# Another order for the first stage and the routing rounds of an attention and mixture-of-experts kernel, with two powers in one operation

## The chip, the cores and the metric

The kernel runs on one core of one Trainium2 chip. The metric is device time in microseconds of one execution. Its engines each execute their own list of instructions strictly in the order written, and meet only at semaphores: TensorE (PE in the profile; its weight loads are PEld), VectorE (DVE), ScalarE (ACT), GpSimd (POOL) and SyncE (SP, which here issues DMAs).

## What is computed

The reference, cut to what matters (x is 2 x 2048 x 128, 16 heads of 8, 8 experts, top 2, hidden size 256):

```python
x = x + layernorm(attention(layernorm(x)))        # attention without softmax, then a mixer
x = x + layernorm(ffn(layernorm(x)))

# attention, per batch and head
proj = x @ proj_n;  pm = proj @ metric_n
dots = pm @ proj.T; nudged = dots @ proj
out  = concat(nudged) @ mixer_w.T + mixer_b

# ffn
logits = xt @ gate_w.T
_, idx = top_k(logits + beta, 2)
probs  = sigmoid(logits[idx])
out    = sum over the two experts of probs * down(silu(gate(xt)) * up(xt))
       + shared_down(silu(shared_gate(xt)) * shared_up(xt))
```

## The kernel before

There is no softmax, so the attention of a batch is one 128 x 128 matrix A: S = xn.T xn over the batch, then a chain of four small products (`link`), each copied out of PSUM by ScalarE (`gram_copy`, `chain_copy`, `LT_copy`, with `head_blocks` on VectorE), and then each row block times A. The 4096 rows are 32 tiles of 128, taken four at a time: 8 steps, four per batch.

**First stage.** Per step: `stats1` (DVE, mean and variance), `ln1` (POOL, the power -0.5 and the shift), `normalise` (ACT, line 521), `gram` (PE, lines 914 and 920: the sum S and the transposes), `xnT_copy` (DVE, line 686). When a batch's S is complete its chain runs (`link`, PE line 926). `weights` transposes the weights once they have landed.

**Routing rounds.** Per step i: `attention(i)` (PE, 946 and 950) into bank 0; `squares(i)` (ACT, 551); `variance2(i)` (DVE, 719); a power on POOL (`power2`, 459); `residual(i)` (DVE, 726 to 739: x1, its mean and variance); a second power (`power3`, 464); `normalise(i)` (DVE, 745); `rows_T(i)` (PE, 982); `xT_copy(i)` (ACT, 558); `logits(i)` (PE, 989); `choose(i)` (DVE, 756 to 773: the top two and their weights, with `tanh` on ACT, 563); `prefix(i)` (PE, 996 and 998); `places(i)` (DVE, 778 to 791: where each row goes in its expert's region, and the running `carry`); eight scatters on POOL (468) that write the rows to the experts' regions in DRAM.

Beside this runs the shared expert: `shared(i, a)` for the halves a = 0 and 1 (PE, 1011: gate and up product, into banks 4 and 5 for a = 0, banks 6 and 7 for a = 1); `silu(i, a)` (ACT, 573); `hidden(i, a)` (DVE, 797: silu times up, which reads the up bank and ends the use of the pair); `shared_down(i)` (PE, 1021); `ysh_copy(i)` (ACT, 577). The two bank pairs are single, so `shared(i, a)` waits for `hidden(i-1, a)`:

```python
after(pe, hid_done, (i - 1) * MC + a + 1)        # in shared(i, a); MC is 2
```

Between them ScalarE and VectorE prepare the weights of expert i: `high(i)` (581), `centre_down(i, ..)` (586 and 591), `low(i)` (DVE, 801).

**The end of the rounds.** After the last `places`, DVE makes `pad_row` and the tables (`make_tables`, 812 to 829), SP writes eight blocks of empty rows (355), and when those and all scatters have landed it loads the first rows of the expert loop, which TensorE transposes first (line 1047). The expert loop (72 slots) and the closing sum follow; apart from the names of two buffers in the closing sum, the change does not touch them.

What sets the order is only the code: the loop over i in each engine's program, written out by hand.

Of the kernel before, what the change touches and what calls it, by code (L numbers as in the profile page):

```python
# [28 lines left out]
def build_sandwich(nc, x, proj, halves, diag, mixer_w, mixer_b, gate_w, beta,  # L29
# [25 lines left out]
    with ExitStack() as ctx:  # L55
# [34 lines left out]
        mhalf = sb("mhalf", [P, G])  # L90
# [31 lines left out]
        vpe2 = [sb(f"vpe2_{u}", [P, G]) for u in range(2)]  # L122
        rstd2 = [sb(f"rstd2_{u}", [P, G]) for u in range(2)]
        st3 = [sb(f"st3_{u}", [P, G, 6]) for u in range(2)]
        mv3 = [sb(f"mv3_{u}", [P, G, 2]) for u in range(2)]
        vpe3 = [sb(f"vpe3_{u}", [P, G]) for u in range(2)]
        rstd3 = [sb(f"rstd3_{u}", [P, G]) for u in range(2)]
# [64 lines left out]
        attn_ps = bank[0]  # L192
        ysh_ps = bank[1]
        xT_ps = bank[2]
# [45 lines left out]
        rstd2_done = sem("rstd2_done")  # L240
# [4 lines left out]
        rstd3_done = sem("rstd3_done")  # L245
# [145 lines left out]
        def _(gp):  # L391
# [33 lines left out]
            def ln1(s):  # L425
# [3 lines left out]
                link(nc.gpsimd.tensor_tensor(rstd1[:, s, :], vpe1[:, s, :], mhalf[:], ALU.pow))  # L429
# [26 lines left out]
            def power2(i):  # L456
                gp.wait_ge(vpe2_done, i + 1)
                after(gp, x1_done, (i - 1) * G)
                nc.gpsimd.tensor_tensor(rstd2[i % 2][:], vpe2[i % 2][:], mhalf[:], ALU.pow).then_inc(rstd2_done, 1)

            def power3(i):
                gp.wait_ge(vpe3_done, i + 1)
                after(gp, xt_done, (i - 1) * G)
                nc.gpsimd.tensor_tensor(rstd3[i % 2][:], vpe3[i % 2][:], mhalf[:], ALU.pow).then_inc(rstd3_done, 1)

            def scatter(i, first, last):
                for n in range(first, last):
# [4 lines left out]
            power2(0)  # L472
            rest_of_constants()
            power3(0)
            power2(1)
            power3(1)
            for i in range(STEPS):
                gp.wait_ge(src_x_done, i + 1)
                gp.wait_ge(src_done, i + 1)
                scatter(i, 0, 1)  # L480
                if 0 < i < STEPS - 1:
                    power3(i + 1)
                scatter(i, 1, 5)
                if i + 2 < STEPS:
                    power2(i + 2)
                scatter(i, 5, 8)
# [11 lines left out]
            for n in range(STEPS):  # L498
# [3 lines left out]
                nc.gpsimd.tensor_scalar(vpe2[u][:], sumsq[u][:], 1.0 / P, EPS, ALU.mult, ALU.add).then_inc(ln4_c, 1)  # L502
                gp.wait_ge(ln4_c, 2 * n + 1)
                nc.gpsimd.tensor_tensor(rstd2[u][:], vpe2[u][:], mhalf[:], ALU.pow).then_inc(ln4_c, 1)

        @block.scalar
        def _(act):
# [6 lines left out]
            nc.scalar.activation(table_in[:], mhalf[:], ACT.Silu)  # L514
# [11 lines left out]
            def weights():  # L526
# [3 lines left out]
                nc.scalar.activation(gwT[:], gwT_ps, ACT.Copy).then_inc(prep_sb, 1)  # L530
                nc.scalar.activation(ones_r[:], ones_row[:], ACT.Copy)
# [15 lines left out]
            def squares(i):  # L547
                act.wait_ge(attn_mm, i + 1)
                after(act, vpe2_done, i - 1)
                for n in range(G):  # L550
                    last = nc.scalar.activation(junk[i % 2][:, n, :], attn_ps[:, n * P:(n + 1) * P], ACT.Square,  # L551
                                                accum_out=sumsq[i % 2][:, n:n + 1])
# [42 lines left out]
            for s in range(QS):  # L595
                normalise(s, 0, G)
                if s == 1:
                    weights()
            gram_copy(0)
            normalise(4, 0, 2)  # L600
            chain_copy(0, 1, T1)
            normalise(4, 2, G)
            LT_copy()
            normalise(5, 0, 2)
            chain_copy(0, 3, R_sb)
            normalise(5, 2, G)
            chain_copy(0, 4, A_sb)
            normalise(6, 0, G)
            squares(0)
            normalise(7, 0, G)  # L610
            squares(1)
            gram_copy(1)
            chain_copy(1, 1, T1)
            act.wait_ge(shared_in, 48)
            centre_down(E, 0)
            chain_copy(1, 3, R_sb)
            chain_copy(1, 4, A_sb)
# [525 lines left out]
```

## Time and profile before

| | us |
|---|---|
| median of 3 runs | 333.26 (332.44 to 334.88) |
| the profiled execution | 329.63 |
| its span | 327.7 |
| TensorE busy | 247.8 (76% of the span) |
| TensorE weight loads | 178.0 |
| POOL busy | 178.5 |
| VectorE busy | 167.5 |
| ScalarE busy | 136.3 |

Busy times are sums over the whole span, in which stages with different limits follow one another. The profiled execution is the one from which all rows below come. A chain of waits lists, in order of time, the work that released the next piece, back from the last instruction. "Issue" in it is time in which the profile shows no wait. The granted clock is that of TensorE, 1.00 for its full 2.4 GHz and 0.50 for 1.2 GHz.

### The profile page before, as it was taken

To read this page: it belongs to the slowest core of one execution; us is meant where nothing else is said; L and a number is where in the kernel's file an instruction comes from. 1 tells how busy PE (TensorE), PEld (TensorE's weight loads), DVE (VectorE), ACT (ScalarE), POOL (GpSimd) and SP (SyncE) were. 2 spreads that over 40 slices of the span, in tenths; PEclk is the share of its full clock that TensorE was granted. 3 is DMA by queue.
4 is the path that set the end of the run, shared out by engine and by line. 5 is a ranking of instruction groups with operands and counts; after the bars stand their busy time and mean duration, and the time that the engine had idled before them with its cause. 6 is when DMAs were issued, how large, how long until landed. Compare 5 with 4: busy or idle time off the path is not lost.

```text
span 327.7 us, 5882 instructions
## 1 busy us (share of the span) xinstructions
PE 247.8 (76%) x1281; PEld 178.0 (54%) x1282; DVE 167.5 (51%) x707; ACT 136.3 (42%) x502; POOL 178.5 (54%) x225
## 2 busy tenths in 40 slices
PE   0667686969669696790599998998899978878740
PEld 0556553546345553550478777776687757763210
DVE  4174564646665565763135455445455545540591
ACT  2546425252552535420435454545454435530460
POOL 7255326587775778777006455554545555562390
PEclk9999769697896978967569999999999999999795
DMA  7790000111111101122222222222222222103951
GB/s 207 235 264 4 8 0 33 43 35 41 41 43 34 42 33 41 44 66 90 58 59 75 77 72 73 73 78 70 74 74 65 63 69 72 53 32 129 357 217 67
DMA packets 28342, 26.33 MB, mean 80 GB/s; under 512 B 7047, under 2 KB 22164, under 8 KB 28321
## 3 DMA queue, kind: packets, MB, share of 16 engines
q1 hardware_dynamic: 21456, 17.41, 17.7%
q0 software_dynamic: 4352, 8.53, 7.8%
q10 hardware_dynamic: 2512, 0.14, 0.5%
q8 instruction: 9, 0.15, 0.2%
q14 instruction: 13, 0.10, 0.1%
HBM read 14.84 MB, written 11.75 MB: 81 GB/s over the span
## 4 chain that ended last, share of the span: by engine, by line
PE 62%; ACT 8%; issue 8%; DVE 4%; another core or an unknown queue 4%; DMA 4%; POOL 4%; ACTq 1%; POOLq 0%; SPq 0%; DVEq 0%
PE bank L1011 14%; PE bank L1090 9%; PE bank L1072 7%; PE bank L1070 5%; PE bank L1021 4%; PE bank L1082 4%; PE bank L1071 4%; PE bank L989 3%; PE bank L950 2%; PE bank L1047 2%; PE bank L914 2%; DMA beta_bc<-in_L_ffn_beta 2%; ACT work L551 2%; DMA xnT<-expert_results 2%
## 5 line engine op out<-in xcount | busy, mean ns | idle before, releaser
L491 POOL DMA_INDIRECT expert_results<-eo,rowt x72 | 70.7, 983 | 71.8 <-DVE eo L875 44.9
L468 POOL DMA_INDIRECT expert_rows<-src,slot x64 | 63.5, 991 | 27.1 <-issue 18.5
L867 DVE TENSOR_TENSOR work<-work,bank 128x256 f32<-128x256 f32 x72 | 30.3, 420 | 42.1 <-ACT work L648 19.8
L648 ACT ACTIVATE work<-bank 128x256 f32<-128x256 f32 x72 | 27.7, 385 | 57.3 <-PE bank L1072 43.0
L1090 PE MATMUL bank<-down,work 128*128 x288 | 46.3, 283 | 5.2 <-DVE eo L875 4.0
L1011 PE MATMUL bank<-xT,gu_f 128*128 128x512 f32 x64 | 47.6, 887 | 0.0
L1090 PEld LDWEIGHTS bank<-down,work 128*128 128x128 f32 x288 | 37.7, 191 | 9.1 <-issue 7.7
L1070 PE MATMUL bank<-gu_hi,rh 128*128 x72 | 35.6, 494 | 2.4 <-DVE rl L859 1.4
L875 DVE TENSOR_SCALAR eo<-bank,rowt 128x128 f32<-128x128 f32 x72 | 24.9, 346 | 23.2 <-PE bank L1090 16.9
L1082 PE MATMUL bank<-ident,work 128*128 128x128 f32 x144 | 28.5, 280 | 6.3 <-DVE work L867 3.8
L655 ACT ACTIVATE work<-bank 128x256 f32<-128x256 f32 x72 | 28.1, 390 | 11.3 <-PE bank L1082 10.0
L1072 PE MATMUL bank<-gu_hi,rl 128*128 x72 | 29.2, 405 | 0.0
L1071 PE MATMUL bank<-gu_lo,rh 128*128 x72 | 28.9, 402 | 0.0
L1082 PEld LDWEIGHTS bank<-ident,work 128*128 128x128 f32 x144 | 17.6, 142 | 16.6 <-DVE work L867 6.2
L989 PE MATMUL bank<-gwT,xT 128*128 128x8 f32 x64 | 11.2, 302 | 20.0 <-ACT xT L558 13.8
L1021 PE MATMUL bank<-down,hT 128*128 128x128 f32 x128 | 17.4, 294 | 9.9 <-ACT ysh L577 9.9
L1021 PEld LDWEIGHTS bank<-down,hT 128*128 128x128 f32 x128 | 17.1, 209 | 13.5 <-issue 13.5
L573 ACT ACTIVATE silT<-bank 128x512 f32<-128x512 f32 x16 | 9.6, 597 | 34.0 <-PE bank L1011 25.0
L1011 PEld LDWEIGHTS bank<-xT,gu_f 128*128 128x128 f32 x64 | 16.1, 279 | 13.1 <-issue 13.1
L859 DVE TENSOR_TENSOR rl<-bank,rh 128x128 fp32r<-128x128 f32 x72 | 20.4, 285 | 4.6 <-ACT rh L641 4.4
L989 PEld LDWEIGHTS bank<-gwT,xT 128*128 128x128 f32 x64 | 10.4, 248 | 21.8 <-ACT xT L558 15.1
L1047 PE MATMUL bank<-ident,rowt 128*128 128x128 f32 x72 | 20.1, 282 | 0.7 <-ACT ysh L577 0.7
(154 smaller groups left out, 424.1 us busy)
## 6 DMA issues: line engine op xcount, KB each, us to landing
rowt<-expert_rows SPq DMA_DIRECT2D x72, 66.0 KB
X<-n_L_attn_in_sequence_bwc SPq DMA_DIRECT2D x8, 256.0 KB, 5.4
X<-expert_results SPq DMA_DIRECT2D x8, 256.0 KB, 5.0
xnT<-expert_results SPq DMA_DIRECT2D x8, 256.0 KB, 6.2
out<-X SPq DMA_DIRECT2D x8, 256.0 KB, 2.5
expert_results<-eo,rowt POOLq DMA_INDIRECT x72
gu_f<-in_L_ffn_gate_proj_w SPq DMA_DIRECT2D x1, 1024.0 KB, 5.9
gu_f<-in_L_ffn_up_proj_w SPq DMA_DIRECT2D x1, 1024.0 KB, 8.7
```

Of the source, the lines that this page charges most:

```text
L468: nc.gpsimd.indirect_dma_start(rows_d, bass.IndirectOffsetOnAxis(ap=slot[i % SRC][:, n // TOPK, n % TOPK:n % TOPK + 1], axis=0), src[i % S ...
L491: nc.gpsimd.indirect_dma_start(res_d, bass.IndirectOffsetOnAxis(ap=rowt[v][:, P:P + 1].bitcast(U32), axis=0), eo[v][:], None, bounds_check ...
L655: nc.scalar.activation(hidT[w].rearrange("p a t -> p (a t)"), hidT_ps[w], ACT.Copy).then_inc(hidT_done, 1)
L867: nc.vector.tensor_tensor(hid[v % 2], sgate[v % 2], gu_ps[v % 2][:, M:2 * M], ALU.mult).then_inc(slot_hid, 1)
L989: last = mm(lg_ps[:, n, :], xT[i % 2][:, n * P:(n + 1) * P], gwT[:], start=True, stop=True)
L1011: last = mm(part[:, :], gu_f[:, E, at:at + P], xT[i % 2][:], start=True, stop=True)
L1021: last = mm(ysh_ps[:, n * P:(n + 1) * P], hT[i % 2][:, a, n * P:(n + 1) * P], down[:, E, a, :], start=a == 0, stop=a == MC - 1)
L1070: mm(gu_ps[u][:, :], hi, gu_hi[:, e, :], start=True, stop=False)
L1071: mm(gu_ps[u][:, :], hi, gu_lo[:, e, :], start=False, stop=False)
L1072: mm(gu_ps[u][:, :], lo, gu_hi[:, e, :], start=False, stop=True).then_inc(slot_mm, 1)
L1082: last = nc.tensor.transpose(hidT_ps[w][:, a * P:(a + 1) * P], hid[w][:, a * P:(a + 1) * P], ident[:])
L1090: last = mm(y_ps[u], hidT[u][:, a, :], down[:, e, a, :], start=a == 0, stop=a == MC - 1)
```

## The change

In a round:

- VectorE: `residual(i+1)` comes before `choose(i)` instead of at the round's end; `hidden(i-1, 0)` comes behind `choose(i)`; `variance2(i+2)` and then `hidden(i-1, 1)` and `low(i-1)` come behind `places(i)`.
- TensorE: `attention(i+2)` comes between `prefix(i)` and `shared(i, 1)`; `shared_down(i-1)` closes the round.
- ScalarE: `second_rows` before `tanh`, and `squares(i+2)` between the two `silu`.
- POOL: one operation `powers(i)` of 128x8 takes the second power of step i and the first of step i+1 together, ahead of the eight scatters, which are no longer split.

In the first stage, `weights` comes behind two grams on PE and behind four normalisings on ACT, the first chain runs with one normalising in between, attention 1 has bank 1, and gram 7, attention 2 and the second batch's chain move into round 0. `centre_down` of the shared expert and a few others move with them.

The diff, cut:

```diff
-            def power2(i):
...
-            def power3(i):
...
+            def powers(i):
+                u, lo, hi = i % 2, 0 if i >= 0 else 1, 2 if i + 1 < STEPS else 1
+                after(gp, vpe3_done, i + 1)
+                if i + 1 < STEPS:
+                    gp.wait_ge(vpe2_done, i + 2)
+                after(gp, xt_done, (i - 1) * G)
+                after(gp, x1_done, i * G)
+                nc.gpsimd.tensor_tensor(rstd[u][:, lo:hi, :], vpe[u][:, lo:hi, :], mhalf[:, lo:hi, :],
+                                        ALU.pow).then_inc(powers_done, 1)
...
             for i in range(STEPS):
+                if i + 1 < STEPS:
+                    powers(i + 1)
                 gp.wait_ge(src_x_done, i + 1)
                 gp.wait_ge(src_done, i + 1)
...
+                scatter(i)
...
+        attn_ps = [bank[1] if i == 1 else bank[0] for i in range(STEPS)]
...
             for i in range(STEPS + 1):
                 if i < STEPS:
                     xT_copy(i)
+                    second_rows(i)
+                    if i == 0:
+                        normalise(7, 0, G)
                     tanh(i)
...
-                    second_rows(i)
                     silu(i, 0)
...
+                    elif i + 2 < STEPS:
+                        squares(i + 2)
                     silu(i, 1)
...
                 if i < STEPS:
                     normalise(i)
                 if i + 1 < STEPS:
-                    variance2(i + 1)
+                    residual(i + 1)
...
-                if i > 0:
-                    for a in range(MC):
-                        hidden(i - 1, a)
-                    low(i - 1)
...
                 if i < STEPS:
                     choose(i)
...
+                if i > 0 and i < STEPS:
+                    hidden(i - 1, 0)
+                if i < STEPS:
                     places(i)
+                if i + 2 < STEPS:
+                    variance2(i + 2)
                 if i == STEPS - 1:
                     make_tables()
-                if i > 0 and i + 1 < STEPS:
-                    residual(i + 1)
+                if i > 0:
+                    if i == STEPS:
+                        hidden(i - 1, 0)
+                    hidden(i - 1, 1)
+                    low(i - 1)
...
+            rows_T(0)
+            logits(0)
+            gram(7)
+            attention(2)
+            pe.wait_ge(route_consts, 1)
+            prefix(0)
+            link(1, 1, S_sb[1][:], Wf)
+            shared(0, 0)
+            link(1, 2, Wf, T1[1][:])
+            link(1, 3, Gm[1][:], mixT[:])
+            link(1, 4, LT[:], R_sb[1][:])
+            shared(0, 1)
+            for i in range(1, STEPS):
+                rows_T(i)
+                logits(i)
+                shared(i, 0)
+                prefix(i)
                 if i + 2 < STEPS:
                     attention(i + 2)
+                shared(i, 1)
+                shared_down(i - 1)
+            shared_down(STEPS - 1)
```

How the instructions then stand. First VectorE in round 2, from the rows that end step 1's work to the logits' first use and beyond; `hT` is `hidden`, `lgb` begins `choose`, `place` begins `places`. Before:

```order
L719 TENSOR_SCALAR vpe_1<-sumsq 128x4 [waits rstd2_done,sumsq_done]
L797 TENSOR_TENSOR hT<-silT,bank 128x512 [waits silu_done] x2
L801 TENSOR_TENSOR gu_lo<-gu_f,gu_hi 128x512 [waits gu_hi_done]
L756 TENSOR_TENSOR lgb<-bank,beta_bc 128x32 [waits logits_mm]
L759 MAX mx<-lgb 128x8 [waits lgb_done]
```

And of the change, the same round from the end of `choose` on:

```order
L768 TENSOR_REDUCE weight<-picked 128x8 [waits prob_c]
L792 TENSOR_TENSOR hT<-silT,bank 128x512 [waits silu_done]
L773 TENSOR_TENSOR place<-bank,carry 128x32 [waits prefix_mm]
L776 TENSOR_SCALAR src<-weight 128x8 [waits prob_c]
L779 TENSOR_TENSOR picked<-chosen,place 128x64 [waits place_c]
L781 COPY src<-ids 128x8
L785 TENSOR_REDUCE slot<-picked 128x8 [waits place_c]
L786 TENSOR_TENSOR carry<-carry,bank 128x8
L714 TENSOR_SCALAR vpe<-sumsq 128x4 [waits powers_done,sumsq_done,place_c]
L792 TENSOR_TENSOR hT<-silT,bank 128x512 [waits silu_done]
L796 TENSOR_TENSOR gu_lo<-gu_f,gu_hi 128x512 [waits gu_hi_done]
```

Both `hT` rows stood ahead of `lgb`; now one stands behind `choose`, the other behind `places` and `vpe`. Second, TensorE in round 2, from the logits (their second row) on; line 1011 is gate and up of a half, 998 the end of prefix. Before:

```order
L989 MATMUL bank<-gwT,xT 128x8 x3
L1011 MATMUL bank<-xT,gu_f 128x512 [waits hid_done]
L1011 MATMUL bank<-xT,gu_f 128x512
L996 MATMUL bank<-mask,below 128x40 [waits th_done,mask_done]
...
L998 MATMUL bank<-mask,ones_b 128x8
L1011 MATMUL bank<-xT,gu_f 128x512 [waits hid_done]
L1011 MATMUL bank<-xT,gu_f 128x512
L1021 MATMUL bank<-down,hT 128x128 [waits ysh_done,hid_done]
L1021 MATMUL bank<-down,hT 128x128 x7
L946 MATMUL bank<-bias_hi,ones_r 128x512 [waits x1_done,xnT_done,chain_sb1]
L946 MATMUL bank<-bias_lo,ones_r 128x512
L950 MATMUL bank<-A_sb,xnT 128x128 x4
```

And of the change:

```order
L989 MATMUL bank<-gwT,xT 128x8 x3
L1011 MATMUL bank<-xT,gu_f 128x512 [waits hid_done]
L1011 MATMUL bank<-xT,gu_f 128x512
L996 MATMUL bank<-mask,below 128x40 [waits th_done,mask_done]
...
L998 MATMUL bank<-mask,ones_b 128x8
L951 MATMUL bank<-bias_hi,ones_r 128x512 [waits x1_done,xnT_done,chain_sb1]
L951 MATMUL bank<-bias_lo,ones_r 128x512
L955 MATMUL bank<-A_sb,xnT 128x128 x4
L1011 MATMUL bank<-xT,gu_f 128x512 [waits hid_done]
L1011 MATMUL bank<-xT,gu_f 128x512
L1022 MATMUL bank<-down,hT 128x128 [waits ysh_done,hid_done]
L1022 MATMUL bank<-down,hT 128x128 x7
```

The attention of two steps ahead moved from the round's end to between prefix and the second half; the waits of the two halves are the same as before.

## Rows read from the trace of the kernel before

**Rows 1.** The page's head: span of the profiled execution, number of instructions.

```profile
span 327.7 us, 5882 instructions
```

**Rows 2.** Chain of waits, one round: start us, us, engine and line.

```profile
113.41 1.06 PE bank L989 x8
114.47 3.19 PE bank L1011 x4
...
117.79 2.08 PE bank L1011 x4
119.87 1.78 PE bank L1021 x16
121.65 0.66 PE bank L946 x2
122.31 1.10 PE bank L950 x8
...
123.44 1.14 ACT work L551 x8
...
126.93 1.06 PE bank L989 x8
```

**Rows 3.** Timeline of VectorE, same round: start us, us, line, out<-in, count, idle before.

```profile
111.17 1.28 DVE L797 TENSOR_TENSOR hT<-silT,bank 128x512 f32<-128x512 f32 x2
...
114.51 0.19 DVE L756 TENSOR_TENSOR lgb<-bank,beta_bc 128x32 f32<-128x32 f32 x1 [1.45 <-PE bank L989]
...
116.44 0.22 DVE L773 TENSOR_REDUCE weight<-picked 128x8 f32<-128x64 f32 x1
```

**Rows 4.** One round as a window: busy us by engine, granted clock, DMA share, GB/s.

```profile
98.80:113.40 14.60, 11.66 (x51) 7.61 (x51) 8.36 (x44) 5.92 (x21) 9.01 (x10) 0.80 0.11 38
```

**Rows 5.** Chain of waits, TensorE pieces of other rounds and of the end.

```profile
43.31 1.88 PE bank L989 x8
...
56.58 1.75 PE bank L989 x8
...
98.80 1.87 PE bank L989 x8
100.67 3.61 PE bank L1011 x4
...
138.16 1.45 PE bank L989 x8
...
157.99 3.77 PE bank L1021 x16
```

**Rows 6.** Timeline of ScalarE, from the ysh copy to xT_copy.

```profile
135.21 0.60 ACT L577 ACTIVATE ysh<-bank 128x512 f32<-128x512 f32 x1 [1.19 <-PE bank L1021]
...
137.54 0.57 ACT L558 ACTIVATE xT<-bank 128x512 f32<-128x512 f32 x1
```

**Rows 7.** Timeline of POOL, one power of a round.

```profile
107.73 1.04 POOL L464 TENSOR_TENSOR rstd<-vpe,mhalf 128x4 f32<-128x4 f32 x1 [0.84 <-DVE vpe L739]
```

**Rows 8.** Timeline of the first stage: normalising on ScalarE, one residual on VectorE.

```profile
7.16 3.18 ACT L521 ACTIVATE hT<-X,shift,rstd 128x128 f32<-128x128 f32 x8
...
18.83 1.65 ACT L521 ACTIVATE hT<-X,shift,rstd 128x128 f32<-128x128 f32 x4 [3.55 <-POOL shift L430]
...
33.45 1.13 DVE L726 SCALAR_TENSOR_TENSOR x<-bank,rstd,X 128x128 f32<-128x128 f32 x4 [1.12 <-POOL rstd L459]
...
35.67 0.17 DVE L739 TENSOR_SCALAR vpe<-mv 128x4 f32<-128x4 f32 x1
```

**Rows 9.** End of the rounds: VectorE's timeline, then the chain of waits.

```profile
143.39 0.19 DVE L778 TENSOR_TENSOR place<-bank,carry 128x32 f32<-128x32 f32 x1 [1.58 <-issue]
...
144.01 0.15 DVE L791 TENSOR_TENSOR carry<-carry,bank 128x8 f32<-128x8 f32 x1
...
146.93 10.29 another core or an unknown queue
...
162.43 0.49 PE bank L1047
```

More of the change, by code:

```diff
@@ L596, in _ @@
                 normalise(s, 0, G)
-                if s == 1:
-                    weights()
+            weights()
             gram_copy(0)
-            normalise(4, 0, 2)
+            bias_copy()
             chain_copy(0, 1, T1)
-            normalise(4, 2, G)
             LT_copy()
-            normalise(5, 0, 2)
+            normalise(4, 0, 1)
             chain_copy(0, 3, R_sb)
-            normalise(5, 2, G)
             chain_copy(0, 4, A_sb)
+            normalise(4, 1, G)
+            squares(0)
+            squares(1)
+            normalise(5, 0, G)
             normalise(6, 0, G)
[L609 to L617, printed above, removed]
             for i in range(STEPS + 1):
@@ L692, in head_blocks @@
                                         ALU.mult).then_inc(chain_sb[b], 1)
-            stats1(0)
-            stats1(1)
-            stats1(2)
+            for n in range(QS):
+                stats1(n)
             xnT_copy(0)
-            stats1(3)
+            stats1(4)
             xnT_copy(1)
+            stats1(5)
+            xnT_copy(2)
+            dve.wait_ge(metric_ready, 2)
+            dve.wait_ge(ubigT_mm, 1)
+            nc.vector.tensor_tensor(metric[:], ubigT_ps, udiag[:], ALU.add).then_inc(metric_ready, 1)
+            xnT_copy(3)
             dve.wait_ge(bias_ready, 1)
@@ L832, in _ @@
             residual(0)
-            xnT_copy(6)
-            xnT_copy(7)
-            head_blocks(1)
+            variance2(1)
+            xnT_copy(4)
+            xnT_copy(5)
             for i in range(STEPS + 1):
@@ L943, in attention @@
                 pe.wait_ge(xnT_done, i + 1)
-                after(pe, x1_done, i * G)
+                if i >= 2:
+                    pe.wait_ge(x1_done, (1 if i == 2 else i) * G)
                 for part in (bias_hi, bias_lo):
-                    mm(attn_ps[:, :], ones_r[:], part[:].rearrange("a i c -> a (i c)"), start=part is bias_hi,
+                    mm(attn_ps[i][:, :], ones_r[:], part[:].rearrange("a i c -> a (i c)"), start=part is bias_hi,
                        stop=False, skip_group_check=True)
@@ L949, in attention @@
                     at = (i % QS * G + n) * P
-                    last = mm(attn_ps[:, n * P:(n + 1) * P], xnT[:, b, at:at + P], A_sb[b][:], start=False, stop=True,
+                    last = mm(attn_ps[i][:, n * P:(n + 1) * P], xnT[:, b, at:at + P], A_sb[b][:], start=False, stop=True,
                               skip_group_check=True)
                 last.then_inc(attn_mm, 1)
-            weights()
             gram(0)
             gram(1)
+            weights()
             gram(2)
@@ L1023, in shared_down @@
                 last.then_inc(ysh_mm, 1)
-            for i in range(STEPS + 1):
-                if i < STEPS:
-                    rows_T(i)
-                    logits(i)
-                    shared(i, 0)
-                    if i == 0:
-                        pe.wait_ge(route_consts, 1)
-                    prefix(i)
-                    shared(i, 1)
-                if i > 0:
-                    shared_down(i - 1)
+            rows_T(0)
[15 more added lines that the diff above has]
+                prefix(i)
                 if i + 2 < STEPS:
                     attention(i + 2)
+                shared(i, 1)
+                shared_down(i - 1)
+            shared_down(STEPS - 1)
             pe.wait_ge(ysh_done, STEPS)
```

109 lines of the change are left out of this document (45 added, 64 removed).

## The prediction

> **What bounds the kernel now.** I read first the span [rows 1]: 327.7 us, in an execution of 329.63 us, so 1.9 us lie around it. The runs shown have a median of 333.26 us, 3.6 us above that execution; my sums are made on 329.63, and I add the 3.6 at the end. Of the span only the first 162 us concern us: the changed code ends where the expert loop begins with its first row transpose [rows 9]. Second, the chain of waits over one routing round [rows 2]. Logits begin at 113.41 and again at 126.93, so a round takes 13.52 us, and nearly all of it is TensorE in its own order (logits, gate and up of half 0, of half 1, down, attention two steps ahead: 10.0 us) followed by ScalarE in its own order (squares, high, centre_down, xT_copy: 3.45 us). VectorE does not appear, because its `hidden` work of the step before was finished at 112.45 [rows 3], ahead of these logits. Third, the granted clock: 0.80 over a round [rows 4], so part of each round runs at half clock (1.2 of 2.4 GHz). Behind the idle 3 us of a round the first gate and up group took 3.19 to 3.61 us, the second 2.08 [rows 2, 5]. At half clock logits took 1.87 us instead of 1.06, and the down product 3.77 instead of 1.78 [rows 2, 5].
>
> **The change in a round.** The number of instructions hardly changes; what changes is who stands behind whom. Follow VectorE in the order rows: `hidden(i-1,0)`, which empties banks 4 and 5, now stands behind `choose(i)`, and `hidden(i-1,1)`, which empties banks 6 and 7, behind `places(i)` and `variance2(i+2)`. TensorE's `shared(i,a)` overwrites just these banks and still waits for `hid_done` of `hidden(i-1,a)`. Two waits arise that the trace of before does not have.
>
> Wait A: TensorE does logits(i), then stands at `shared(i,0)` until `choose(i)` has used those logits and `hidden(i-1,0)` has run: 2.15 us from the start of lgb to the end of weight, plus 0.64 (half of 1.28) [rows 3]. Prefix, attention and all else on TensorE queue behind it.
>
> Wait B: `shared(i,1)` now stands behind attention(i+2), and waits for `hidden(i-1,1)`, thus for squares(i+2) (1.14) [rows 2], variance2 (0.17, as the vpe row) [rows 8] and `hidden` (0.64). `shared_down(i-1)` queues behind it, then on ScalarE ysh_copy, high, centre_down and xT_copy(i+1), without which the next logits cannot begin.
>
> So a round is now one closed ring. From the end of variance2, in us, with bounds where the clock decides:
> hidden 0.64; shared half 1, 2.08 to 3.61, I take 3.0; shared_down 1.78 to 3.77, I take 2.5; ysh_copy to the end of xT_copy 2.90 (135.21 to 138.11) [rows 6]; logits 1.06 to 1.87, I take 1.5; choose 2.15; hidden 0.64; shared half 0, 2.08 to 3.61, I take 3.4; prefix 0.13 (117.66, where the first group ends, to 117.79); attention 0.66 + 1.10 = 1.76 [rows 2], no row at half clock, so at most the double 3.52, I take 2.2; squares 1.14; variance2 0.17; five hand-overs of 0.03 to 0.05 (123.41 to 123.44 in [rows 2]; 138.11 to 138.16 in [rows 5, 6]), 0.2.
> Sum: 16.7 at full clock, 24.3 at half, 20.6 as taken. Against 13.52 that is +7.0 us (+3.2 to +10.8).
>
> Why in between: every stretch of matmuls now follows an idle time of 2 to 3 us and is only 4 to 7 us long. In the trace a group behind such an idle time ran near half clock (3.19, 3.61) [rows 2, 5], so half 0 gets 3.4; what came later in a stretch was mostly full again, so attention stays nearer its 1.76. Half 1 and the down product follow the shorter wait B and lie in the middle.
>
> I weigh one rule here. The Trainium skill, Perfetto Trace Analysis, section Optimizing Tensor Performance, says that independent matmul groups should rotate through PSUM banks, so that the emptying of one overlaps the matmuls of the next. The kernel does rotate (half 0 in 4 and 5, half 1 in 6 and 7), and by that rule neither wait would exist: the round would be the old ring less squares, and the sum the gain named as the first rival. The order rows speak against it, since the emptying instruction stands behind work that needs a later matmul of the same queue.
>
> **The round's other parts.** The two powers: before, two operations of 128x4, 1.04 us each [rows 7]; now one of 128x8. No row has it; between 1.04 (nothing for the width) and 2.08 (double), I take 1.5, being unable to tell. The rest of SP's and POOL's queues does not change: eight scatters and one power per round. The power now waits for variance2, but normalise(i+1) and rows_T(i+1) need it only by the time xT_copy runs, about 8 us later in the ring (0.64 + 3.0 + 2.5 + 2.3); 2.08, plus four normalising operations, fit under that. So it costs nothing in the ring. The same cover hides x1 of the next step ahead of the choice: residual(i+1) lasts 2.39 us (33.45 to 35.84) [rows 8], and VectorE would otherwise idle. If the cover went, each would cost its own length per round. Squares(i+2) moved before silu(i,1) is no saving, since it is now in the ring through wait B.
>
> **The start.** Before, S waited for the fourth batch of xn (ready at 20.48) [rows 8], because stats1(3) stood behind xnT_copy(0) and that behind weights(). Now normalising 2 and 3 follow 0 and 1 directly on ScalarE from 10.34 (7.16 + 3.18); at 1.65 us each [rows 8] xn(3) is there at 13.6, 6.9 us earlier, and the first chain no longer has grams 4 and 5 between its links, so its last copy comes at about 20. Two normalisings, two grams and xnT_copy(5) then stand ahead of normalise(0); I get logits(0) at about 33 against 43.31 [rows 5]. But this is spent in round 0: gram(7), attention(2), squares(2), the four links of the second chain, shared(0,0) between them, power, normalise(1) and residual(2) (2.39) ahead of head_blocks(1), then shared(0,1), which waits for A_sb of the second chain, silu, centre_down twice, high and xT_copy(1) follow one another, some 23 us (21 to 24) in place of 13.27. Logits(1) come at about 56 (54.6 to 57.2) against 56.58 [rows 5]: -0.6 us (-2.0 to +0.6).
>
> **The end.** Logits(6) to logits(7) has no attention, squares and variance2 any more (2.2 + 1.14 + 0.17 + 0.05), but places (0.77, from 143.39 to 144.16) [rows 9] in their stead: 17.8 against 11.23 (126.93 to 138.16) [rows 2, 5], +6.5 (+3.2 to +9.0). From logits(7) to the end of carry: 1.5 + 2.15 + 0.64 + 3.4 + 0.13 + 0.77 + 0.1 = 8.7 against 6.0 (138.16 to 144.16) [rows 5, 9], +2.7 (+0.9 to +3.3). From there to the first row transpose it took 18.3 us (144.16 to 162.43) [rows 9]: SP's pad writes, POOL's last eight scatters and the first row load, a chain that is unchanged. TensorE's own end (hidden(6,1) now behind the tables, shared(7,1), two down products, two ysh copies) comes to about 18.5 us after carry, so it just fits: +0.2, taken as nothing. Before, the ysh copy in that end was released 10.29 us late by something the profile does not name [rows 9]; it lay beside SP's chain, and a release at the same moment would now find the down product only just done.
>
> **Sum.** -0.6 + 5 x 7.0 + 6.5 + 2.7 = +43.6 us: 329.63 + 43.6 = 373.2, with the 3.6 between that execution and the median 376.8; I say 376. All at full clock: -2.0 + 16.0 + 3.2 + 0.9 = +18.1, 351 by the median. All at half: +0.6 + 54 + 9 + 3.3 = +67, 400.
>
> **Rivals.** First, the other side: the banks are emptied in time and waits A and B are not seen. Then a round is 13.52 less the 1.14 of squares, now beside shared half 1: -0.6 - 6 x 1.14 = -7.4, 326 us by the median. It decides if `hidden(i-1,0)` ends before logits(i) do; against it stands that VectorE executes its list in order and `choose(i)` reads these logits. Chance 0.03, with a further 0.02 that waits smaller than I think just balance the gains and the time stays where it was.
>
> Second, full clock: a ring of 16.7 us and 351 us. For it speaks a second group of 2.08 us [rows 2]; against it that each stretch is now shorter than in a round that already had 0.80. Chance 0.08.
>
> Third, half clock throughout: a ring of 24.3 us and 400 us. For it, 3.77 us for a down product after an idle time of 10 us [rows 5]; against it, stretches of 7 us, in which the trace mostly regained full clock. Chance 0.19. The Trainium skill, TensorE: Matmul & The Clock Gate, section Part 1, says "the default state is throttled, and activity releases the throttle"; with the idle shares of this ring that leans towards this third rival, not the second.
>
> **How the numbers follow.** My forecast, the mixed ring, has the remaining 0.68. It spans rings of about 18.5 to 22.5 us, 364 to 389. The range 356 to 396 leaves out the first rival, most of the second and part of the third, about 2 in 10. About 1% is what a measurement of this kernel can tell from no change. Faster by over 1%: 0.03; within 1%: 0.02; slower by over 1%: 0.95.
>
> **What would show it.** In the profile after: logits about 20.6 us apart; before each first gate and up group of a round a TensorE idle time of some 3 us ended by VectorE's hT; a second of about 2 us before half 1; granted clock under 0.8 in the rounds; logits(0) near 33 and logits(1) near 56; a power of 128x8 between 1.04 and 2.08 us; 18 us from carry to the first row transpose. I am wrong if half 0 starts right behind logits, or if the rounds are not the longer part.

## The result, and the profile after

The changed kernel takes 375.57 us (median of ten runs, 369.17 to 379.71) against 330.37 us for the kernel before (ten runs, 324.89 to 334.88): a ratio of 1.137, with an interval of 1.125 to 1.150. Ratios and intervals, here and below, compare only the faster executions of each kernel (those within 1.5% of its fastest, of two states), so they need not be the quotient of the medians. Forecast were 376 us in a range of 356 to 396, and slower. So the total is met; whether the steps are met too is another question, taken up below. The execution profiled took 374.12 us, of which this is the span, to be held against [rows 1]:

```profile
span 372.4 us, 5870 instructions
```

The span is 44.7 us longer (372.4 - 327.7). Where the 44.7 us lie is read from the starts of the logits and of the first row transpose:

| stretch | before, us | after, us | difference | forecast |
|---|---|---|---|---|
| start to logits(1) | 56.58 | 58.37 | +1.8 | -0.6 |
| logits(1) to logits(6), five rounds | 70.35 | 106.11 | +35.8 | +35 |
| logits(6) to logits(7) | 11.23 | 16.15 | +4.9 | +6.5 |
| logits(7) to the end of carry | 6.0 | 8.6 | +2.6 | +2.7 |
| carry to the first row transpose | 18.3 | 15.6 | -2.6 | 0 |
| from there to the end | 165.3 | 167.5 | +2.2 | 0 |

One round as the chain of waits of the changed kernel gives it (start us, us, what), in answer to [rows 2]:

```profile
103.06 1.06 PE bank L989 x8
104.12 3.43 issue
107.55 3.78 PE bank L1011 x4
...
111.45 0.70 PE bank L951 x2
...
112.28 2.24 issue
...
115.36 3.44 PE bank L1011 x4
118.80 1.78 PE bank L1022 x16
120.58 0.44 PE bank L982 x4
121.02 2.55 issue
123.57 1.06 PE bank L989 x8
```

In [rows 2] half 0 followed the logits without a gap and half 1 followed half 0 after the short prefix. Now TensorE stands twice: 3.43 us behind the logits (wait A; 2.84 to 3.45 in the rounds of this execution) and again behind the attention (wait B, 2.12 us idle in the timeline below; the 2.24 us of "issue" in the chain are the rest of the attention and ScalarE's squares). The 2.55 us behind `rows_T` are ScalarE's ysh_copy to xT_copy and existed before.

Who ends the two waits is in the timeline (start us, us, engine, line, out<-in, count, and in brackets the idle time before and what ended it), in answer to [rows 3, 7]:

```profile
104.75 0.19 DVE L751 TENSOR_TENSOR lgb<-bank,beta_bc 128x32 f32<-128x32 f32 x1 [5.31 <-PE bank L989]
...
106.82 0.68 DVE L792 TENSOR_TENSOR hT<-silT,bank 128x512 f32<-128x512 f32 x1
...
114.62 0.69 DVE L792 TENSOR_TENSOR hT<-silT,bank 128x512 f32<-128x512 f32 x1
114.83 1.67 POOL L463 TENSOR_TENSOR rstd<-vpe,mhalf 128x8 f32<-128x8 f32 x1 [8.70 <-issue]
115.36 3.44 PE L1011 MATMUL bank<-xT,gu_f 128*128 128x512 f32 x4 [2.12 <-DVE hT L792]
```

VectorE goes through `choose` (from lgb on) and only then `hidden(i-1,0)`, whose end at 107.50 lets half 0 go at 107.55. The second `hT` ends at 115.31 and lets half 1 go at 115.36. Both are the waits that the order rows of the two kernels foretold. The joined power (1.67 us) starts behind `vpe` and ends at 116.50, while TensorE is in half 1.

Over the whole span the cost has one line on the page (busy us and mean ns, then idle time before and what ended most of it). Before and after:

```profile
L1011 PE MATMUL bank<-xT,gu_f 128*128 128x512 f32 x64 | 47.6, 887 | 0.0
...
L1011 PE MATMUL bank<-xT,gu_f 128*128 128x512 f32 x64 | 56.4, 1034 | 40.5 <-DVE hT L792 30.3
```

That is 40.5 us of idle time, where there was none, and 8.8 us of longer matmuls. The profile has 30.3 us of it ended by `hT`; most of the rest are waits A that it calls "issue", as the one of 3.43 us. The round as a window (us, busy us by engine in the order TensorE, its weight loads, VectorE, ScalarE, POOL, then granted clock, DMA share and GB/s), against [rows 4]:

```profile
103.06:123.57 20.51, 12.41 (x51) 7.47 (x51) 8.13 (x44) 5.92 (x22) 9.48 (x10) 0.75 0.08 28
```

TensorE is at work for 12.4 of 20.5 us, where it was 11.7 of 14.6, and at a granted clock of 0.75, where it was 0.80. Over all five rounds the clock is 0.70, where it was 0.83.

### The profile page after: what moved, and what is told of

The parts are those of the page before. It is cut to its first block, busy times and chain, and to the rows that moved or that the text cites. A ratio compares the mean times of both kernels' runs of the same rounds, so it can differ in the third digit from the quotient of the medians.

```text
span 372.4 us, 5870 instructions
## 1 busy us (share of the span) xinstructions
PE 262.4 (70%) x1281; PEld 184.6 (50%) x1282; DVE 166.3 (45%) x707; ACT 136.7 (37%) x502; POOL 175.0 (47%) x218
## 3 DMA queue, kind: packets, MB, share of 16 engines
q1 hardware_dynamic: 21456, 17.41, 15.6%
## 4 chain that ended last, share of the span: by engine, by line
PE 53%; issue 21%; DVE 9%; ACT 6%; POOL 4%; DMA 3%; ACTq 1%; SPq 1%; POOLq 0%; DVEq 0%; another core or an unknown queue 0%
PE bank L1011 11%; PE bank L1082 8%; PE bank L1100 8%; PE bank L1092 5%; PE bank L1080 4%; PE bank L1081 4%; PE bank L1022 3%; DMA xnT<-expert_results 2%; PE bank L917 2%; DVE hT L792 2%; PE bank L1057 2%; DVE work L870 2%; PE bank L989 1%; ACT work L647 1%; POOL expert_rows L468 1%
## 5 line engine op out<-in xcount | busy, mean ns | idle before, releaser
L1011 PE MATMUL bank<-xT,gu_f 128*128 128x512 f32 x64 | 56.4, 1034 | 40.5 <-DVE hT L792 30.3
L1011 PEld LDWEIGHTS bank<-xT,gu_f 128*128 128x128 f32 x64 | 18.4, 317 | 58.6 <-DVE hT L792 31.9
L463 POOL TENSOR_TENSOR rstd<-vpe,mhalf 128x8 f32<-128x8 f32 (+1 forms) x9 | 13.7, 1524 | 69.1 <-issue 52.7
L1092 PEld LDWEIGHTS bank<-ident,work 128*128 128x128 f32 x144 | 17.1, 141 | 21.3 <-DVE work L870 11.1
L989 PE MATMUL bank<-gwT,xT 128*128 128x8 f32 x64 | 10.1, 285 | 20.0 <-ACT xT L554 12.3
L751 DVE TENSOR_TENSOR lgb<-bank,beta_bc 128x32 f32<-128x32 f32 x8 | 1.5, 191 | 45.9 <-PE bank L989 32.2
L1022 PEld LDWEIGHTS bank<-down,hT 128*128 128x128 f32 x128 | 18.3, 220 | 6.8 <-issue 6.8
L862 DVE TENSOR_TENSOR rl<-bank,rh 128x128 fp32r<-128x128 f32 x72 | 20.4, 284 | 2.9 <-ACT rh L640 2.8
L917 PE MATMUL bank<-hT 128*128 128x128 f32 x64 | 11.9, 345 | 12.6 <-ACT hT L515 12.6
```

Source lines behind the costliest of these rows:

```text
L1011: last = mm(part[:, :], gu_f[:, E, at:at + P], xT[i % 2][:], start=True, stop=True)
L1022: last = mm(ysh_ps[:, n * P:(n + 1) * P], hT[i % 2][:, a, n * P:(n + 1) * P], down[:, E, a, :], start=a == 0, stop=a == MC - 1)
L1092: last = nc.tensor.transpose(hidT_ps[w][:, a * P:(a + 1) * P], hid[w][:, a * P:(a + 1) * P], ident[:])
```

## The experiments

Ratios are to the kernel before on the same chip: 330.8 us for the first four experiments, 328.5 for the next four, 332.4 for the last two. These are three chips, and the changed kernel was not run on them again, so totals set against it, or against an experiment of another group, go across chips. A single run has no interval; the kernel before itself spreads by some 10 us, so of a single run the length of a round says more than the total. Rounds are the mean over logits(1) to logits(6) of the profiled execution, 14.07 us before and 21.22 after, and the clock is the one granted in that stretch.

| kernel | us | ratio to before | round, us | clock over five rounds |
|---|---|---|---|---|
| before | 330.4 | 1 | 14.1 | 0.83 |
| after | 375.6 | 1.137 | 21.2 | 0.70 |
| 1 both `hidden` ahead of the choice | 335.4 | 1.027 | 14.5 | 0.79 |
| 2 `hidden` of half 0 alone | 368.4 | single run | 20.2 | 0.60 |
| 3 `hidden` of half 1 behind that of half 0 | 349.8 | single run | 17.2 | 0.75 |
| 4 before, both `hidden` behind the choice | 346.4 | single run | 17.4 | 0.78 |
| 5 both waits filled with matmuls | 366.1 | single run | 18.8 | 0.86 |
| 6 two powers apart again | 373.2 | single run | 21.1 | 0.71 |
| 7 as 1, and two powers apart | 331.1 | 1.000 | 13.7 | 0.81 |
| 8 before, `xT_copy` ahead | 322.1 | 0.981 | 12.3 | 0.89 |
| 9 as 2, and wait B filled | 345.6 | single run | 16.2 | 0.84 |
| 10 as 5, fewer in wait A | 349.3 | single run | 17.3 | 0.89 |

**1. Both waits undone.** The theory is that the late place of the two `hidden` costs nearly all; the rival that the rest of the new order does.

```diff
+                if i > 0:
+                    hidden(i - 1, 0)
+                    hidden(i - 1, 1)
+                    low(i - 1)
                 if i < STEPS:
                     choose(i)
...
-                if i > 0 and i < STEPS:
-                    hidden(i - 1, 0)
...
-                    hidden(i - 1, 1)
-                    low(i - 1)
```

> The changed kernel, but hidden(i-1,0), hidden(i-1,1) and low(i-1) stand ahead of choose(i) on VectorE, as before the change; all else as changed. Theory (the two waits of TensorE for hidden make the loss): both waits go, a round falls from 20.5 us to 12.5 to 13.5, the tail gains some 2 us, and the time comes to about 326 us (322 to 332). Rival (the place of attention, squares or the joined power makes the loss): rounds stay at 18 us or more, 355 to 375 us.

Measured: 335.38 us (331.27 to 337.59), ratio 1.027 (1.013 to 1.041). The rounds are back at 14.5 us, so some 40 of the 45 us hang on the place of these lines. The 326 us expected (322 to 332) and the rounds of 12.5 to 13.5 us were not reached; a round of its chain of waits says what is in the way:

```profile
93.39 2.99 issue
...
96.39 1.68 POOL rstd L463
...
98.10 1.29 DVE src L740 x4
...
99.80 0.60 ACT xT L554
...
100.45 1.26 PE bank L986 x8
```

(Line numbers on TensorE's side are lower by 3: 986 is the logits.) POOL stands 2.99 us ahead of the joined power, and `normalise` (`src`, 740), a row transpose, `xT_copy` and the logits follow it one by one. The power lies in the path here; that it costs time there, experiment 7 tests. Not all of the 2.99 us is explained: in this round ScalarE's squares, which the power waits for through `vpe`, begin at 94.85, some 2.0 us behind the modelled end of the attention (91.73 + 1.16), and in two other rounds some 1.2 us behind it.

**2. Wait A alone undone.** If the waits just add up, 3.4 us a round come back.

```diff
+                if i > 0 and i < STEPS:
+                    hidden(i - 1, 0)
                 if i < STEPS:
                     choose(i)
...
-                if i > 0 and i < STEPS:
-                    hidden(i - 1, 0)
```

> The changed kernel, but hidden(i-1,0) alone stands ahead of choose(i). Theory: wait A goes (the 3.4 us idle between logits and the first gate and up group), wait B stays; a round falls to about 17.1 us, the time to 345 to 350 us. If the waits only replace one another, a round stays near 20 us.

Measured: 368.43 us, a miss by some 20. One round in its chain of waits, and the same round as a window:

```profile
100.35 1.87 PE bank L989 x8
102.22 3.61 PE bank L1011 x4
...
106.78 3.60 issue
...
111.23 3.78 PE bank L1011 x4
115.01 2.83 PE bank L1022 x16
```

```profile
100.35:120.83 20.48, 15.81 (x52) 10.29 (x52) 8.12 (x44) 5.92 (x22) 9.50 (x10) 0.58 0.08 28
```

Wait A is gone, half 0 starts right behind the logits, and the round is as long as in the changed kernel, 20.48 against 20.51 us (over five rounds 20.2 against 21.2). TensorE is busy for 15.81 us instead of 12.41 with the same work: it gives back 3.40 of the 3.43 us, at a granted clock of 0.58 instead of 0.75. Logits take 1.87 instead of 1.06, the down product 2.83 instead of 1.78, half 1 3.78 instead of 3.44, and the 3.60 us of "issue" hold an attention of slower matmuls too.

**3. Wait B alone undone.**

```diff
                 if i > 0 and i < STEPS:
                     hidden(i - 1, 0)
+                    hidden(i - 1, 1)
...
-                    hidden(i - 1, 1)
+                        hidden(i - 1, 1)
```

(The last line now stands under the branch for `i == STEPS`.)

> The changed kernel, but hidden(i-1,1) stands right behind hidden(i-1,0), ahead of places(i) and variance2(i+2). Theory: wait B goes (2.1 us between attention and the second gate and up group), wait A stays; a round falls to about 18.4 us, the time to about 360 us. If the waits only replace one another, a round stays near 20 us.

Measured: 349.81 us, better than the 360 expected: 4.0 us a round, where wait B alone is 2.1. Half 1 follows the attention without a gap and is faster at once (one round in the timeline of TensorE; its line 1012 is gate and up):

```profile
96.39 3.78 PE L1012 MATMUL bank<-xT,gu_f 128*128 128x512 f32 x4 [2.91 <-DVE hT L792]
...
102.21 1.88 PE L1012 MATMUL bank<-xT,gu_f 128*128 128x512 f32 x4
```

Half 0, behind the wait that stayed, is at 3.78 us; half 1, with none ahead, at 1.88 instead of 3.44 (2.77 in the round after). In 2 and 3 one wait each was taken away; once next to nothing came back, once nearly twice the wait. So the two are not independent costs, and the clock is what joins them. That was argued at this point, not shown; experiments 5, 9 and 10 test it.

**4. The late `hidden` in the kernel before.** The other direction: only the place of the two `hidden` and `low` is changed in the kernel before, so that wait A alone arises.

```diff
+                if i < STEPS:
+                    choose(i)
                 if i > 0:
...
                 if i < STEPS:
-                    choose(i)
                     places(i)
```

> The kernel before, with one edit: hidden(i-1,0), hidden(i-1,1) and low(i-1) stand behind choose(i) instead of ahead of it. Theory: wait A alone arises, logits are followed by 3.4 us of idle TensorE, a round grows from 13.5 to about 17.4 us and the time to 354 to 358 us. Rival (the loss needs the other moves of the change): the time stays within 1% of before.

Measured: 346.37 us, 16 us above the kernel before; the expectation was 8 to 12 us higher. Its chain of waits (1012 is gate and up):

```profile
108.15 2.84 issue
110.99 3.78 PE bank L1012 x4
...
114.89 2.28 PE bank L1012 x4
```

The wait is 2.84 us: hand-over, 2.15 for `choose` and 0.65 for `hidden`, as worked out in the prediction, and half 0 behind it is at 3.78. The five rounds give 17 us (5 x 3.4), about the whole difference. From logits(2) on each took 17.1 to 17.3 us. The total was expected too high since the expectation counted from 13.5 us a round where the mean before is 14.07, since logits(1) came 2.4 us earlier (54.17), and since the end is shorter by 3.2: 15.1 us from pad_row to the first row transpose (164.87 to 179.97), nearer to the changed kernel's than to the 18.3 of before.

**5. The waits kept, but filled.** Six unread matmuls are put behind the logits and four behind the attention, into the bank of the row transposes when nothing in it is needed any more. The waits stay; TensorE just does not stand still in them.

```diff
+            def filler(n):
+                for _ in range(n):
+                    mm(xT_ps[:, 0:256], ident[:], gu_f[:, E, 0:256], start=True, stop=True)
...
                 logits(i)
+                filler(6)
                 shared(i, 0)
...
                     attention(i + 2)
+                    filler(4)
                 shared(i, 1)
```

> The changed kernel, with matmuls that nobody reads put into the two waits (six of 128x256 behind logits(i), four behind attention(i+2), into the idle bank 2), so that TensorE hardly idles there. Theory (of a round's 20.5 us some 3.5 are the half clock that idle TensorE brings; the waits for hidden themselves stay): both gate and up groups fall from 3.78 and 3.44 us to about 1.9, a round to about 16.7 to 17.2 us, the time to 348 to 354 us with added work. Rival (the clock is not what sets these groups): groups unchanged, rounds of 20.5 us or more, 374 us or more.

Measured: 366.1 us, less gained than expected. The timeline of TensorE shows that the mechanism holds and that the dose was wrong (line 1028 is the filler):

```profile
99.75 4.51 PE L1028 MATMUL bank<-gu_f,ident 128*128 128x256 f32 x12
104.10 1.88 PE L1011 MATMUL bank<-xT,gu_f 128*128 128x512 f32 x4
...
109.95 1.99 PE L1011 MATMUL bank<-xT,gu_f 128*128 128x512 f32 x4 [0.39 <-DVE hT L792]
```

Both groups fell, from 3.78 to 1.88 and from 3.44 to 1.99 us, but the six fillers need 4.51 us and half 0 now waits for them instead of `hidden`. This left it to a further run with fewer fillers, number 10.

**6. The two powers apart**, as before, in the changed kernel: the lines `powers(i)` replaced by `power2` and `power3` of the kernel before, with the scatters split again.

> The changed kernel, but with the two powers of a round as two operations of 128x4 on POOL, the one of residual(i+2) in the middle of the scatters, as before the change. Theory (the joined power of 1.64 to 1.68 us is covered by the ring of the waits): rounds stay at 20.5 us, the time at 372 to 377 us. Rival (the joined power is late and part of the ring): rounds fall by 1 us or more, under 368 us.

Measured: 373.23 us, as expected, and rounds of 21.1. The joined power is no part of the ring in the changed kernel, as the prediction said.

**7. Both waits undone and the powers apart**, the edits of 1 and 6 together.

> As e1_both_back (hidden and low ahead of choose), and the two powers as two operations on POOL. Theory: without the waits the joined power is in the ring (power, normalise, transpose, logits, attention, squares, variance2, power), since normalise(i+1) has to wait for variance2(i+2); split, a round falls from the 14.65 us of e1_both_back to about 13.3 us and the time from 335 to about 327 us. Rival (the joined power costs nothing there either, TensorE and its clock bound): rounds of 14 us or more, 331 to 336 us.

Measured: 331.1 us (326.28 to 334.23), ratio 1.000 (0.994 to 1.006). The time lies among those of the rival (331 to 336), the rounds of 13.7 us between the 13.3 expected and the rival's 14. Against experiment 1, on another chip, the ratio falls by 0.027, some 9 us (4 to 14 by the two intervals), and in the two profiled executions a round falls by 0.8 us, so with the waits gone the joined power costs about 1 us a round (0.8 by the rounds, 1.3 if the 9 us are spread over seven). With the late `hidden` and the joined power both taken back, all that is left of the change (the order of the first stage, x1 ahead of the choice, the attention between the halves, squares ahead) is together worth nothing that can be measured.

**8. A version that beats both.** In the kernel before, the idle time ahead of the logits is ScalarE's order: `xT_copy(i+1)` stood behind `high(i)` and `centre_down(i)` for step i, which no one waits for so early.

```diff
-                if i < STEPS:
-                    xT_copy(i)
+                if i == 0:
+                    xT_copy(0)
...
                 if i + 2 < STEPS:
                     squares(i + 2)
+                if i + 1 < STEPS:
+                    xT_copy(i + 1)
                 if i < STEPS:
```

> The kernel before, with xT_copy(i+1) on ScalarE ahead of high(i) and centre_down(i). Theory (in the round before the change the next logits wait 3.1 us, 1.8 of them for the weight preparation of ScalarE): the round falls from 13.5 to about 12.6 us, where POOL's 8 scatters and 2 powers bind, and the time by 5 to 7 us, to about 324 us. Rival (the clock takes it back): within 1% of before.

Measured: 322.06 us (319.40 to 323.16), ratio 0.981 (0.973 to 0.989), thus faster by 1 to 3%. The round is 12.3 us, and its chain of waits has left TensorE for POOL:

```profile
81.54 1.04 POOL rstd L459
...
82.78 1.03 POOL expert_rows L468
...
87.63 1.04 POOL rstd L464
```

Eight scatters of 0.64 to 1.09 us with mostly 0.30 us between them and two powers of 1.04 us make up the round. The next gain would have to come from there.

**9. Experiment 2 with wait B filled.** Here the two explanations of experiment 2 part: either the round is held at 20.5 us by something else and the slow matmuls only fill it, or the half clock holds it.

```diff
+                if i > 0 and i < STEPS:
+                    hidden(i - 1, 0)
                 if i < STEPS:
                     choose(i)
...
                     attention(i + 2)
+                    filler(3)
                 shared(i, 1)
```

> The changed kernel with hidden(i-1,0) ahead of the choice, as in the second experiment (368.4 us, rounds of 20.48), and three unread matmuls of 128x256 on TensorE behind attention(i+2), ahead of shared half 1. There wait A was gone, but logits took 1.87, half 0 3.61, half 1 3.78 and the down product 2.83 us, all near half clock, and only wait B (2.12 us idle before half 1) was left for TensorE in mid-round. Theory (the time of wait A was given back as half clock): with wait B filled, half 1 falls to about 2.0, the down product to 1.8 and logits to 1.1, so a round takes 16 to 17.5 us, and the whole 346 to 354 us. Rival (the round of 20.5 us is held by something else, and the slow groups only fill it): rounds stay at 20 to 20.5 us and the whole at 364 to 370.

Measured: 345.64 us, rounds of 16.2. Adding work to TensorE's list took 23 us off, 20 of them in the five rounds. Its chain of waits in one round, and the round as a window:

```profile
98.99 2.16 PE bank L1028 x6
101.15 1.94 PE bank L1011 x4
103.09 1.78 PE bank L1022 x16
```

```profile
91.94:107.86 15.92, 13.37 (x57) 9.03 (x57) 8.13 (x44) 5.92 (x22) 9.49 (x10) 0.77 0.11 36
```

The granted clock of the round is 0.77 instead of 0.58. So it was the half clock that held the round of experiment 2 at 20.5 us; why it came out at just the length of the changed kernel's is not shown. Half 1 and the down product are back at 1.94 and 1.78 us. Not every round is alike: they take 14.5 to 17.6 us, and logits are at 1.06 us in some and at 1.87 in others.

**10. Experiment 5 with four fillers in wait A** instead of six.

```diff
                 logits(i)
-                filler(6)
+                filler(4)
                 shared(i, 0)
```

> As the fifth experiment, but with four unread matmuls in place of six in wait A; there the six ran up to 4.51 us and so outlasted the wait of 3.43 us, which set the start of half 0. Theory (clock): both groups of gate and up stay at 1.7 to 2.0 us, and the fillers now end inside the wait, so a round takes 17 us in place of 20.5 and the whole 350 to 358 us. Rival (the fillers' length was not the reason, TensorE's idle time ahead of logits brings the half clock back anyway): 362 to 368, as the fifth.

Measured: 349.27 us, rounds of 17.0 us from the second on (93.73, 110.75, 127.76, 144.79). In its chain of waits:

```profile
111.80 3.52 PE bank L1028 x8
115.32 1.72 PE bank L1011 x4
```

Half 0 behind the fillers takes 1.72 us instead of 3.78. In this round `hT` has ended at 114.59, so the fillers still outlast the wait, by some 0.6 us; the total is just under the 350 to 358 expected. The waits themselves, all of VectorE's and ScalarE's work and its order are those of the changed kernel; only TensorE's unread matmuls are added. So of the 7 us that the change cost per round, some 4 are half clock in and behind the waits, which is shown here. The other 3 are put down to the waits as such by subtraction only: the kernel before runs its rounds at a granted clock of 0.83, this one at 0.89, so the two differ by more than the waits.

## Why the prediction was right, step by step

**The mechanism** stands as forecast: two new waits, where they were foretold, each ended by VectorE's `hT` (experiments 1, 3 and 4 take away or make them one by one). Forecast was idle time of some 3 and some 2 us; measured 3.43 and 2.12. The clock was forecast under 0.8; it is 0.75. The Trainium skill (Perfetto Trace Analysis, section Optimizing Tensor Performance) says that independent matmul groups should rotate through PSUM banks, so that the emptying of one overlaps the matmuls of the next. Here that did not save the round: the kernel rotates through two pairs of banks, and TensorE stood 3.43 and 2.12 us for them all the same, since the instructions that empty them are late in VectorE's list.

**The ring of 20.6 us** against 20.51 measured is closer than its terms deserve; that is luck. By the rows above: half 1 3.44 (3.0 taken), half 0 3.78 (3.4), both too low by 0.8 together. Down product 1.78 (2.5), logits 1.06 (1.5), attention 111.45 to 113.28, thus 1.8 (2.2), all too high, by 1.5 together. The size of the clock effect was put at about the right amount (3.9 us above the sum at full clock were taken, and the two groups stand 3.1 us above its 2.08 each) but in the wrong place: I spread it over all pieces of a stretch, while in this steady round nearly all of it sits in the two groups straight behind the waits. The rest is a term that the sum lacked: `lgb` began 0.63 us after the modelled end of the logits (104.12 to 104.75), where in [rows 2, 3] and in experiment 4 it was 0.04. It is not in every round: without it, the round from 144.06 still took 20.42 us.

**The five rounds**, +35.8 against +35: here too two misses cancel, by luck. Before, I took 13.52 us for each, from one round; the mean was 14.07. After, the first two rounds were 22.60 and 22.09 us, the other three 20.4 to 20.5. The timeline of the first shows why, where logits, half 1 and, nearly, the down product are at half clock:

```profile
58.37 1.87 PE L989 MATMUL bank<-gwT,xT 128*128 128x8 f32 x8 [3.86 <-ACT xT L554]
...
71.24 3.78 PE L1011 MATMUL bank<-xT,gu_f 128*128 128x512 f32 x4 [2.42 <-DVE hT L792]
74.81 3.17 PE L1022 MATMUL bank<-down,hT 128*128 128x128 f32 x16
```

**The start.** Logits(0) came at 34.09 (33 forecast), logits(1) at 58.37 (56): round 0 took 24.3 us, above its bound of 24, and logits(1) lie outside the 54.6 to 57.2. The gain of 9 us in the first stage was indeed spent in round 0, and more than all of it.

**The last rounds.** Logits(6) to logits(7) took 16.15 us instead of 17.8, since half 1 (1.98) and the down product (1.8) were at full clock there, where I had taken 3.0 and 2.5.

**The end** is the one step that failed by its mechanism. I took the 18.3 us from carry to the first row transpose as SP's chain of pad writes, scatters and row load, unchanged; in the changed kernel the stretch took 15.6 us, and in experiments 3 and 4 15.2 and 15.1. Two things in it were wrong. First, the row of 10.29 us in [rows 9] stood in the very chain that ended the stretch, and I set it down as lying beside it. Second, SP's chain was no fixed length. Its pad writes and its row loads before, then after:

```profile
145.46 12.15 SPq L355 DMA_DIRECT2D expert_rows<-empty_row  x8
159.89 5.05 SPq L369 DMA_DIRECT2D rowt<-expert_rows  x9
...
190.40 4.03 SPq L354 DMA_DIRECT2D expert_rows<-empty_row  x8
202.64 3.49 SPq L368 DMA_DIRECT2D rowt<-expert_rows  x6
```

The first row load was issued 15.7 us behind carry before (159.89 less 144.16) and 13.4 us after, since the eight pad writes took 12.15 us to be issued before and 4.03 after. Where TensorE waits for the rows themselves (experiments 1, 3 and 4), the first transpose follows this issue by 1.9 to 2.0 us. By that the rows were there at about 161.8 before, some 0.6 us ahead of the transpose, so that with the row load where it was, the stretch could have been shorter by no more than that even without the 10.29 us. What made the pad writes slow is open. After, SP's chain and TensorE's own end, which I had put at 18.5 us, come out within some 0.3 us of each other, and TensorE's is the last:

```profile
202.17 2.04 PE bank L1022 x16
...
204.23 0.60 ACT ysh L573
...
204.88 0.34 PE bank L1057
```

**The total** of 376 against 375.57 owes something to luck as well: the 3.6 us between the profiled execution and the median of three runs are 0.7 us against the median of ten (330.37 - 329.63). The change itself was forecast at +43.6 us; by the medians it is +45.2, by the spans +44.7.

**The joined power** measured 1.64 to 1.68 us, inside its bounds of 1.04 and 2.08, and costs nothing in the ring (experiment 6). That its cover could go was named, at its own length per round; experiments 1 and 7 put it at about 1 us.

**The rivals.** "Banks emptied in time" fell at once. Of the two on the clock, half clock throughout (a ring of 24.3 us) did not come, but came nearer in experiment 2, where the granted clock is 0.58, with logits and both groups at their slow length and the down product between its two. Full clock throughout would be a ring of 16.7 us; experiment 10, with the waits in place and filled, has 17.0, near the sum at that end. The Trainium skill (TensorE: Matmul & The Clock Gate, section Part 1) says that throttled is the default and activity releases it. Experiments 9 and 10 agree, with half 1 falling from 3.78 to 1.94 us and half 0 from 3.78 to 1.72 when unread matmuls fill the idle time ahead of them.

What went wrong in the expectations is the same thing: for experiments 2 and 3 the waits were taken as separate costs to be subtracted.

**What stays open:** why `lgb` is 0.63 us late in some rounds of the changed kernel and not in others (at 145.15 it is on time), what the 10.29 us before were, and what made the pad writes slow there. The 2.2 us behind the first row transpose say little: that stretch, the same code in all but buffer names, took 162.5 to 167.8 us in the twelve profiled executions. Not tried was which of the remaining edits gain and which lose in experiment 7, where they sum to nothing.

## What to carry to other kernels

An instruction that empties a PSUM bank belongs ahead of anything on its engine that waits for a later matmul: two bank pairs did not help while the emptying stood behind work that needed TensorE's next results. In these rounds a wait of TensorE could cost its length and then slow matmuls behind it (1.5 to 2.1 us for each group of four; not always, since the 2.55 us ahead of the logits are followed by logits of 1.06 us in most rounds of the changed kernel), so waits cannot be priced or removed one at a time; look at the granted clock of the round as well as at the wait. And an edit that costs nothing under a longer path (the joined power) has to be priced again when that path is shortened.

## What the runs showed of the hardware

- Taking away a wait of 3.43 us left the round as it was (20.51 and 20.48 us), because the same matmuls took 3.40 us longer, at a granted clock of 0.58 instead of 0.75. Adding three matmuls of 128x256 to that kernel's rounds then shortened them by 4 us.
- A power of 128x8 on POOL takes 1.64 to 1.68 us against 1.04 for 128x4 [rows 7]: joining two saves 0.4 of 2.08 us, while the second half's inputs must now be there for both.
- A reader of TensorE's results sometimes began long after their modelled end, with no cause in the profile: the ysh copy in [rows 9] (the row of 10.29 us, 9.2 of them behind the modelled end), and in experiment 1 twice near the end of the rounds, ahead of `ysh` and of `lgb`, as its chain of waits shows:

```profile
137.99 4.10 another core or an unknown queue
...
143.95 5.93 another core or an unknown queue
```

The matmuls read there end in the timeline at 139.1 and 147.4, and the two readers start at 142.11 and 149.91, so 3.0 and 2.5 us late, while TensorE in the second case was already in its next group. Like the 0.63 us of `lgb` and the late squares of experiment 1 this is left open; the modelled ends may be part of it.
